# Moving the second half of the values and of the context within a pipelined attention step, and starting the rounds of key scores in other banks

**Trace summary.** The page is one execution under the profiler, slowest core; times in us unless marked ns, Lnnn a source line. Parts: engine busy times, 40 slices in busy tenths (PEclk is TensorE's granted clock), DMA queues, the critical chain, the costliest instruction groups (busy, mean ns, idle before and its releaser), DMA issues.

```text
span 534.7 us, 9197 instructions
## 1 busy us (share of the span) xinstructions
PE 457.3 (86%) x3314; PEld 362.9 (68%) x3314; DVE 392.7 (73%) x704; ACT 306.5 (57%) x471; POOL 183.5 (34%) x193
## 2 busy tenths in 40 slices
PE   4778989898989897641189999999999999999993
PEld 3443454454545453331089999999999999999993
DVE  3755788897978788758457787777867788777761
ACT  3436547464646543301367776887768777687760
POOL 6590242627354644416002313124131243212411
PEclk9979999999989999866589999999999999999997
DMA  6463030121220202111686766777578775776400
GB/s 179 124 212 109 2 98 1 53 87 57 83 91 1 79 2 80 40 39 70 203 310 222 248 201 213 262 247 246 178 230 273 230 232 182 245 258 223 130 21 21
DMA packets 56334, 77.30 MB, mean 145 GB/s; under 512 B 9163, under 2 KB 47180, under 8 KB 56289
## 3 DMA queue, kind: packets, MB, share of 16 engines
q1 hardware_dynamic: 52272, 65.51, 38.3%
q0 software_dynamic: 4016, 11.20, 6.0%
HBM read 65.50 MB, written 11.77 MB: 145 GB/s over the span
## 4 chain that ended last, share of the span: by engine, by line
PE 43%; DMA 2%; DVE 2%; ACT 2%; issue 1%; SPq 1%; POOL 0%; POOLq 0%
PE O L1403 19%; PE S L1390 15%; PE T L1390 8%; DMA g<-bins 2%; DVE h_l L1328 1%; PE X L1376 1%; ACT h_h L1288 1%; ACT h_f L1284 1%; DVE w_l L1310 0%; POOL out L1253 0%; DVE xe L1323 0%; SPq L284 0%; SPq L1227 0%; SPq L283 0%; DVE o L1342 0%
## 5 line engine op out<-in xcount | busy, mean ns | idle before, releaser
L1253 POOL DMA_INDIRECT out<-o,o_idx x39 | 64.8, 1662 | 210.3 <-DVE o L1342 174.3
L1403 PE MATMUL O<-w_h,h_h 128*128 128x256 f32 x312 | 91.8, 294 | 2.7 <-DVE h_l L1328 2.3
L1403 PE MATMUL O<-w_h,h_l 128*128 128x256 f32 x312 | 88.2, 283 | 0.0
L1403 PE MATMUL O<-w_l,h_h 128*128 128x256 f32 x312 | 88.2, 283 | 0.0
L1390 PE MATMUL S<-xeT_h,w_h 128*128 128x256 f32 (+1 forms) x240 | 67.8, 283 | 2.1 <-DVE xeT_l L1333 2.1
L1390 PE MATMUL S<-xeT_l,w_h 128*128 128x256 f32 (+1 forms) x240 | 68.1, 284 | 0.0
L1390 PE MATMUL S<-xeT_h,w_l 128*128 128x256 f32 (+1 forms) x240 | 68.0, 283 | 0.0
L1328 DVE TENSOR_TENSOR h_l<-h_f,h_h 128x512 fp32r<-128x512 f32 x78 | 51.9, 689 | 21.5 <-ACT h_h L1288 21.5
L1315 DVE TENSOR_TENSOR w_l<-w_raw,w_h 128x2048 fp32r<-128x2048 f32 x23 | 52.7, 2290 | 16.1 <-ACT w_h L1275 16.1
L1403 PEld LDWEIGHTS O<-w_h,h_h 128*128 128x128 f32 x312 | 59.4, 190 | 5.3 <-DVE h_l L1328 2.9
L1403 PEld LDWEIGHTS O<-w_l,h_h 128*128 128x128 f32 x312 | 59.6, 191 | 0.0
(11 more groups left out here) (193 smaller groups left out, 1030.3 us busy)
## 6 DMA issues: line engine op xcount, KB each, us to landing
w_raw<-W SPq DMA_DIRECT2D x46, 1024.0 KB, 7.0
g<-bins SPq DMA_DIRECT2D x16, 260.0 KB, 2.8
xt<-x SPq DMA_DIRECT2D x8, 512.0 KB, 4.8
pay<-x SPq DMA_DIRECT2D x8, 512.0 KB, 3.5
bins<-padding POOLq DMA_DIRECT2D x2, 1170.0 KB, 8.2
mi<-mask SPq DMA_DIRECT2D x8, 128.0 KB, 4.9
miT<-maskT SPq DMA_DIRECT2D x8, 128.0 KB, 2.7
g<-bins SPq DMA_DIRECT2D x7, 130.0 KB, 2.1
```

What stands on the lines that cost most here:

```text
L1253: pool.indirect_dma_start(out=out_rows, out_offset=bass.IndirectOffsetOnAxis(ap=o_idx[b.h][:, t:t + 1], axis=0), in_=o_sb[b.h][:, t, :], i ...
L1403: mm = pe.matmul(O[t][:, 0:H], hh[b.h][:, f, z], ww[b.h][:, f, :], start=(f == 0 and n == 0), stop=(f == FC - 1 and n == 2))
```

**Old kernel.**

- time, median of 3 runs (lowest to highest): 535.43 us (534.21 to 535.65)
- the profiled execution: its time, its span: 536.53 us, 534.7 us
- TensorE matmuls busy over the span: 457.3 us (86%)
- VectorE busy: 392.7 us (73%)
- ScalarE busy: 306.5 us (57%)
- GpSimd busy: 183.5 us (34%)
- L749, reciprocal of `den` on VectorE: 16 times, 3342 ns each

**Reference program.**

```python
qh = split_heads(layernorm(x) @ Wq.T + bq); kh, vh = split_heads(ctx @ Wk.T + bk), split_heads(ctx @ Wv.T + bv)
scores = where(mask == 0, -1e9, qh @ kh.T / sqrt(16))
x = x + tanh(g_xattn) * (concat(softmax(scores) @ vh) @ Wo.T + bo)
h = layernorm(x)
route = sigmoid(h @ Wr + br)                 # 8 experts
e = argmax(route)
x = x + tanh(g_ffn) * max(route) * (gelu(h @ W1[e]) @ W2[e])
```

**Change tried.**

- TensorE multiplies the second half of a block's values (`values(b, 1)`) in the block's own step, between its third and its last token scores, and no longer in the next step behind the first key scores. ScalarE copies the sums (`sums(b, 1)`) in the same step accordingly.
- VectorE does both halves of `context(b)` at the end of the step. The second half stood behind the routing of the next step.
- A round of key scores puts the maxima into T0 and T1 first, then into X0 and X1; the first round waits for what guards X only ahead of X.
- The router's logits are transposed into O0 in place of S0; for that the first values wait for `onehot`, and the projection no longer does.
- Four buffers `p_f` hold the exponentials, not eight.

```diff
-        NPB = 8
+        NPB = 4
# ScalarE, step
                     if d is not None:
                         route_exp(d)
-                    if c is not None and b is not None:
-                        sums(c, 1)
...
-                    if b is not None and a is None:
+                    if b is not None:
                         sums(b, 1)
# VectorE, route
-                        z[:], SC[0][:, 0:P].rearrange("p (t e) -> p t e", t=T)[:, :, 0:E],
+                        z[:], O[0][:, 0:P].rearrange("p (t e) -> p t e", t=T)[:, :, 0:E],
# VectorE, step
                     if b is None and c is not None:
-                        context(c, 1)
                         first(n, d)
...
                         first(n, d)
-                    if c is not None:
-                        context(c, 1)
...
                     if b is not None:
                         context(b, 0)
+                        context(b, 1)
# TensorE, key_scores
-                        pe.wait_ge(s["xnT_ready"], HC * min(b.k + 2, NBLK))
-                        wait(pe, s["x1T_ready"], HC * (b.k - 1))
-                        wait(pe, s["zT_ready"], b.k - 1)
                     else:
...
-                    for j in range(4 * g, 4 * g + 4):
+                    for j in (4 * g + 2, 4 * g + 3, 4 * g, 4 * g + 1):
                         wait(pe, s["exp_done"], NPAIR * b.k + j - 3)
+                        if g == 0 and j == 0:
+                            pe.wait_ge(s["xnT_ready"], HC * min(b.k + 2, NBLK))
+                            wait(pe, s["x1T_ready"], HC * (b.k - 1))
+                            wait(pe, s["zT_ready"], b.k - 1)
                         pe.matmul(KS[j % 4][:], sel[:, j, :], mx[b.h][:], start=True, stop=False)
# TensorE, values
+                    if g == 0:
+                        wait(pe, s["onehot_ready"], b.k - 1)
...
-                        pe.matmul(O[0][STRIP * j:STRIP * (j + 1), :], vbd[:, g, j, :], p_f[4 * g + j][:], start=True, stop=True)
+                        pe.matmul(O[0][STRIP * j:STRIP * (j + 1), :], vbd[:, g, j, :], p_f[j][:], start=True, stop=True)
                     for j in range(4):
-                        pe.matmul(O[1][STRIP * j:STRIP * (j + 1), :], head_ones[:], p_f[4 * g + j][:], start=True, stop=True)\
+                        pe.matmul(O[1][STRIP * j:STRIP * (j + 1), :], head_ones[:], p_f[j][:], start=True, stop=True)\
                           .then_inc(s["pv_done"], 1)
# TensorE, project
                     pe.wait_ge(s["ctx_done"], 2 * b.k + 1)
-                    wait(pe, s["onehot_ready"], b.k)
# TensorE, turn_logits
-                    pe.wait_ge(s["mx_ready"], min(c.k + 3, NBLK))
-                    pe.transpose(SC[0][:, 0:P], zT[:], identf[:]).then_inc(s["zT_done"], 1)
+                    pe.wait_ge(s["den_ready"], 4 * min(c.k + 2, NBLK))
+                    pe.transpose(O[0][:, 0:P], zT[:], identf[:]).then_inc(s["zT_done"], 1)
# TensorE, step
                         turn_logits(d)
-                    if c is not None and b is not None:
-                        values(c, 1)
                     if a is not None:
                         queries(a)
...
                         token_scores(a, 2)
-                    if b is not None and a is None:
+                    if b is not None:
                         values(b, 1)
```

**After the run.** Change in run time: +2.8%.

| | before | after |
|---|---|---|
| time, median (lowest to highest) | 535.54 us (534.21 to 538.71) | 551.25 us (548.10 to 554.16) |
| ratio to before, 95% interval | | 1.0283 [1.0211, 1.0356]: slower |
| profiled execution: time, span | 536.53 us, 534.7 us | 554.16 us, 552.4 us |
| TensorE, VectorE busy | 457.3 us, 392.7 us | 470.8 us, 397.2 us |
| copy of the maxima `mx` of step 9 begins | 203.88 us | 222.06 us |

The loss lies in the first stage: at its last block the profiled execution is 19.7 us behind, at the end 17.7 us. TensorE does the same matmuls, yet its busy time grew by 13.5 us.

The account below looks back on a forecast made before the run. The prediction took the attention stage's ring of dependent work as the bound, with TensorE nearly full and in two of its waits. 13.3 - 2.8 + 1 + 2.5 = +14 us gave 549 us, range 541 to 558.

Parts of the forecast that it names:

- the values' new place: Attention stage, between third and last token scores: the second values delay the last maxima 1.9 us in seven steps, +13.3 us.
- the banks' order: Key scores beginning in the T banks no longer wait for the copy of the transposed rows: 5 x 0.55 = 2.8 us back.
- two terms, 1 and 2.5: First values waiting for onehot behind both contexts: +1 us over the full steps, +2.5 us in the step without queries.
- The routing's delay: In full steps, onehot behind both contexts arrives just as the queries end: 0 to 0.4 us each, say +1 us.
- a reason for "more": TensorE's new gaps could lower its granted clock and make the loss larger; no size given.
- The step without queries: First values, begun at 209.99, wait for onehot at about 213.5; the projection's own wait hides some: +2.5 us.

**Why the prediction's total was right and its terms were not.**

The prediction was 549 us, slower by about 14; the kernel took 551.25 us against 535.54, slower by 15.7 us or 2.8%. The total held by luck: the price of the values' new place was 4.1 us too large, the gain from the banks' order 4.4 us too small, and the prediction had 3.5 us (in two terms, 1 and 2.5) where the runs showed 14.2.

**The main cause of the loss is what holds the first values of a block, and it is two things that end at nearly the same moment.** Taking the second values out from under the exponentials left TensorE idle for 1.98 us before the queries. Behind that gap the granted clock was 0.50, and the queries took 5.37 us where they had taken 3.67. At the same time VectorE did both halves of the context (the division by the sums) ahead of the routing, so that onehot, the last product of the routing for which the first values now wait, ended 10.33 us after the start of the step, which is the start of the copy of the maxima (8.19 before). Filling the gap with two matmuls of 1.88 us gave the queries their 3.67 us back, and the values began at 10.59 us as before, now waiting for onehot: 549.33 us. Putting the second context back brought onehot to 7.36 us, and the slow queries held the values to 10.28 us: 546.11 us. With both the values began at 8.71 us and the kernel took 537.07 us. Singly the two gained 1.9 us (not clear of noise) and 5.1, together 14.2. One step shows it without that noise: step 6 took 27.65 us in the changed kernel, 27.69 with the gap filled, 27.36 with the second context put back, and 26.02 with both. That is how two limits at the same place behave. In the profiled executions the five steps with queries and routing are 10.1 us shorter with both, and the two steps with queries and no routing, where the clock alone counts, 5.7 us. That is more than 14.2 in all, as the profiled execution of the changed kernel was its slowest of four (554.16 us).

**The values' new place costs time, as predicted, a little less.** The prediction priced 1.9 us in each of seven steps, 13.3 us, with the argument that in the old place they cost nothing, because the queries wait for the exponentials anyway. The mechanism held: the queries begin 5.12 us behind the copy with the values in the gap or without them. Where they now stand, between the third and the last token scores, VectorE waits 2.12 us for the last scores instead of 0.40. Compare two kernels that both have work in the gap and differ in the values' place: the kernel before with only the banks' order changed, and the changed kernel with the gap filled by two matmuls and the second context put back. A full step takes 24.34 us in the first and 26.02 in the second. They differ also in the logits' place, in the sums' place on ScalarE and in the number of buffers `p_f`, which no run took apart; but the step's 1.7 us is just the growth of VectorE's wait (0.41 to 2.12 us). The whole kernels differ by 537.07 - 527.84 = 9.2 us. Steps 3 to 8 give 10.2 of it. Step 2 takes 1.4 off (23.12 to 21.68 us): no values stood under its exponentials in the old place either, and with the two extra matmuls ahead of them its queries took 3.63 us in place of 6.66.

**The banks' order was mis-sized.** A round of key scores that starts in the T banks was to bring 5 x 0.55 = 2.8 us back, from the length of the hidden T matmuls. Done alone it took the kernel from 535.06 to 527.84 us, 7.2 us. It is worth 0.8 us in a full step, because TensorE had stood 1.24 us idle ahead of those scores and now stands 0.23. And the one slow step is gone from the profile: the kernel before ran its step 7 in 26.38 us with the values behind the key scores at half the clock, 24.32 us with the new order. But steps 4 to 6 of the kernel before had the same wait (1.24 to 1.27 us) and kept the full clock, so this is one event in one execution; that the shorter wait prevents it is not shown.

**The routing's delay was mis-sized, and this was the step that failed.** The first values of a block now wait for onehot, and the prediction said that it comes just as the queries end, at 0 to 0.4 us each, about +1 us in all. It came later than that: with the gap filled and the queries at full speed, onehot ended 10.33 us behind the copy and the values began at 10.59, which is 1.0 us later than in the kernel before (9.56). The prediction also didn't carry on its own gain: with the banks' order the values could have begun at 8.7 us, so onehot is 1.9 us late in each step with routing. **The clock was named and not priced**: it appeared only as a reason for "more", although the change opened a wait of nearly 2 us right ahead of the 3.67 us of queries. Either limit alone holds the values back by 1.6 to 1.9 us in a full step, some 8 to 9 us over five of them; the 14.2 us measured hold both, and the two steps without routing besides.

**The step without queries** (step 9) was priced at +2.5 us. There TensorE waited 7.25 us for onehot. From the copy of the maxima of step 9 to the last block's multiply it took 40.3 us before (203.88 to 244.16) and 41.8 us after (222.06 to 263.90), so +1.6 us, less than foreseen. The same stretch took 42.1 us in the kernel before with only the banks' order changed, where its values wait for no onehot, so between single executions 1.6 us is not clear of noise, and this term is neither confirmed nor refuted.

In terms of time: 535.1 - 7.2 (banks) + 9.2 (the values' place) + 14.2 (the two limits on the first values) = 551.3, against the predicted 535.4 - 2.8 + 13.3 + 1 + 2.5. The measured sum closes by itself, as each term is the difference of two measured kernels, and the last term is the least sharp: the changed kernel's executions lie between 548.10 and 554.16 us, those of the kernel with both limits gone between 535.79 and 539.41.

The Trainium skill, "TensorE: Matmul & The Clock Gate", "What's actually happening", says that TensorE's default state is the throttled one and that activity releases it. This case agrees: the granted clock was 0.50 behind the gap and 1.00 again before the queries ended. Its section "HAM oscillation — how this bites in real kernels" tells of a loop in which each tile starts slow because of the wait ahead of it; here each of the steps 4 to 7 did so, with 5.2 to 5.4 us of queries. It was not so every time: with the second context put back, the queries of step 3 took 3.67 us behind an idle 2.24 us.

**What to carry to other kernels.**

Work that stood under another engine's wait was free twice here: it cost no time there, and it kept TensorE's clock for what followed. Before such work is moved, price the gap that it leaves (here 1.7 us on the next 3.67 us of matmuls) as well as the place where it lands. When a change brings one input of a wait earlier and another later, recompute both arrivals from the new start. And when undoing one suspected cause gives almost nothing back, undo two together before clearing either: a full step gained nothing with one limit removed, 0.3 us with the other, and 1.6 with both.

**What the runs showed of the hardware.**

**A VectorE instruction with two inputs in SBUF seems to have stood still while GpSimd added the bias.** In the changed kernel's step 8 the multiply of the second context took 2.65 us where it takes 0.69, and ended 0.55 us behind the end of GpSimd's addition (201.71 to 202.26). The timeline of both engines:

```profile
199.37 2.34 POOL L422 TENSOR_TENSOR pay<-pay,bo_b 128x1024 f32<-128x1024 f32 x1 [4.11 <-DMA pay<-x]
...
199.61 2.65 DVE L749 TENSOR_TENSOR ctxn<-cn,rden 128x512 f32<-128x512 f32 x1
```

The kernel before shows the same with an overlap at the tail, again ending 0.55 us behind GpSimd (140.09 to 140.64):

```profile
137.73 2.36 POOL L422 TENSOR_TENSOR pay<-pay,bo_b 128x1024 f32<-128x1024 f32 x1
...
139.26 1.38 DVE L751 TENSOR_TENSOR ctxn<-cn,rden 128x512 f32<-128x512 f32 x1
```

Onehot ended 1.4 us later in step 8 than in the steps ahead (11.75 us behind the copy against 10.33), and that step took 29.23 us. The Trainium skill, "SBUF — State Buffer", "Who interferes with whom", says that a VectorE instruction with two SBUF inputs contends with a GpSimd one that reads SBUF; both traces agree. No run here moved the addition away, so it is read from timelines and not isolated.

**Behind an idle stretch of 2 us the clock was mostly halved, though not always.** In the changed kernel TensorE stood idle for 1.97 to 2.29 us ahead of the queries in each of steps 2 to 8. In step 6 its granted clock was 1.00 ahead of the gap and in it, and 0.50 in the first part of the queries; the queries of all seven steps took 5.2 to 6.7 us in place of 3.67. With two extra matmuls in the gap and the second context put back, TensorE stood idle for 0.25 us there, and the clock was 1.00 throughout steps 4 to 7. Two cases fit less well. In one step of another kernel the queries ran at full speed behind 2.24 us of idle time. And the kernel before lost the clock once, in its step 7, where TensorE had stood idle for 1.24 us ahead of the key scores; behind the same wait in steps 4 to 6 it kept it.
